# Self-attention loop of a fused decoder: VectorE's copies and row sums behind the maxima, ScalarE's squares, value copies and context copy ahead of the exponentials

## The chip, the cores and the metric

The kernel runs on one core of a Trainium2 chip. The core has five engines with a queue each, and they wait for each other by semaphores: TensorE (PE, with its weight loads shown as PEld), VectorE (DVE), ScalarE (ACT), GpSimd (POOL) and SyncE (SP), which issues the transfers. The metric is the device time of one execution in microseconds (us); the median of several runs is given.

## The reference, cut to what matters

The program is a two-layer decoder in float32: six sublayers, each followed by a residual sum and a layer norm. The change lies in the fourth, self-attention with 32 heads of 16 columns, over 2 batches of 256 rows:

```python
qkv = hidden_states @ w_attn + b_attn
scores = jnp.einsum('bqhd,bkhd->bhqk', q, k) * SCALE      # SCALE = 1 / 16
bias = slopes[:, None, None] * rel[None, :, :]            # rel = key position - query position
scores = jnp.where(causal[None, None], scores + bias[None], -jnp.inf)
attn = jax.nn.softmax(scores, axis=-1)
out = jnp.einsum('bhqk,bkhd->bqhd', attn, v).reshape(B, S, HIDDEN)
```

The fifth sublayer is a cross-attention whose keys and values come from a context of 2 x 512 rows that nothing before it changes: `k = ctx @ k_proj_w.T` (8 heads of 128 columns, each row scaled by its root mean square) and `v = ctx @ v_proj_w.T`. The kernel computes these keys and values inside the self-attention loop.

## The kernel before

Everything is written out engine by engine: each engine has a function that issues its instructions in a fixed order, and `wait_ge` on named semaphores ties them together. No scheduler moves anything, so the order in the code is the order in the queue.

The self-attention loop makes CT = 8 passes (`pe_body`, `dve_body`, `act_body`, `pool_body`, with pass number i); the first and the last are written apart, the six between them run in a hardware loop of two passes a turn. A pass handles four heads and has eight units u = 0 to 7, a unit being one head of one batch (query rows 0 to 127 against 128 keys, rows 128 to 255 against 256 keys, together KQ = 384 columns). In the same pass the context product for 128 rows of the context is made: keys in two halves of 512 columns at u = 0, 1 and u = 2, 3, values at u = 4, 5 and u = 6, 7, each unit taking six matmuls (L1548 to L1550; three matmuls for each product, since operands are split into a high and a low part).

What happens to one unit, and where:

- PE `scores(u)` (L1714, L1715) into bank 1 + u % 2. It waits until the maxima two units back are done.
- DVE `maxima(u)` (L1274, two instructions with an accumulator read each): score plus bias, negated, with the row minimum, so that -min is the row maximum.
- ACT `exponentials(u)` (L796, two with an accumulator read each): the exponential with the row sums into `zsum`.
- DVE `two_parts(u)` (L1236, L1238): the probabilities as a high and a low half-precision part, `phl`.
- PE `transpose_probs(u)` (L1684) two units later, at step u + 2, into a PSUM bank.
- `transposed_out(u)`, the copy of these transposes into `ptb`: on DVE for even u (L1243), on ACT for odd u (L784).
- PE `probs_values(u)`, the value product (P·V, L1699), at step u + 2 behind that step's six context matmuls. It waits for its `ptb`, and at steps 2 and 6 also for `rows_sum` of the two heads before (`pv_out`).

So at step u TensorE runs, in this order: the transposes of unit u - 2, the scores of unit u, six context matmuls, the value product of unit u - 2, and at some steps transposes that prepare others (stacked queries and keys L1674 at u = 0, 1, 5, 6; keys of the cross-attention L1740 at u = 4, 7). Where a step below is called "u", it is this step of TensorE; units u - 2 below zero are those of the pass before.

Beside them stand: DVE's `rows_sum` (L1248, the sum of three partial products of two heads out of PSUM, at u = 2 and 6), `rows_out` (L1255 to L1260, division by the row sums, three short instructions), `key_sum` (L1281, L1284) and `key_rows` (L1290), which scale the cross-attention's keys; ACT's `copy_stack` (L775 to L779: stacked queries and keys from PSUM, `qt`, `kza`, `kzb`), `key_square` (L803), `keys_out` and `values_out` (L809, L817: finished keys and values into `kf`, `vf`) and `context_high` (L733, the high part of the next context tile, to which POOL's `context_low`, L477, adds the low part). POOL also makes the bias (L560), the stacks (L531 to L544) and a power (L553) between `key_sum` and `key_rows`. The value half of the context product at u = 4 waits for `key_rows(0)`, since both use bank 6.

Of the kernel before, what the change touches and what calls it, by code (L numbers as in the profile page):

```python
# [41 lines left out]
def decoder_kernel(nc, x, ctx, ctxT, amask, w0T, m0T, qs, wfT, fbias, centT, asg,  # L42
                   waT, ba, wpT, bp, wqT, wkT, wvT, woT, nw, wbT, bb, raT, br, lb, const, out):
    with ExitStack() as st:
# [637 lines left out]
        def _(act):  # L682
# [98 lines left out]
            def transposed_out(i, u):  # L781

                act.wait_ge(pt_psum, i * 8 + u + 1)
                act.activation(ptb[:, 1, :], bank16f[4][:, 0:2 * KQ], ACT.Copy).then_inc(pt_odd, 1)  # L784

            def act_body(i, odd, first=False, last=False):
                def exponentials(u):
                    e, hd, b = u // 4, u // 2 % 2, u % 2
                    for q in range(2):
                        cols = slice(0, P) if q == 0 else slice(P, KQ)  # L790
                        z = e * 8 + (2 * b + q) * 2 + hd
                        act.wait_ge(mx_done, i * 16 + 2 * u + q + 1)
                        if u % 4 == 0 and q == 0 and not first:
                            act.wait_ge(o_out, i * 2 - 1 + e)
                        r = rowp[:, u % 2, cols]
                        act.activation(r, r, ACT.Exp, scale=-1.0, bias=nrm[:, 2 * (u % 2) + q:2 * (u % 2) + q + 1],  # L796
                                       accum_out=zsum[:, z:z + 1]).then_inc(ex_done, 1)

                def key_square(h):
                    act.wait_ge(kv_done, i * 4 + h + 1)  # L800
                    if h or not first:
                        act.wait_ge(k_sum, i * 2 + h)
                    act.activation(yb[:, 1, :], bank[6 + h][:], ACT.Square).then_inc(k_square, 1)  # L803

                def keys_out(h):
                    act.wait_ge(b0_full, i * 6 + (5 if h == 0 else 6 if last else 8))
                    if last:
                        act.wait_ge(kv_done, 4 * CT)
                    act.activation(kf[:, 4 * h:4 * h + 4, bass.ds(i * P, P)],  # L809
                                   bank[0][:].rearrange("p (g k) -> p g k", g=4), ACT.Copy, scale=wqk)\  # L810
                        .then_inc(b0_free, 1)

                def values_out(h):
                    act.wait_ge(kv_done, i * 4 + 3 + h)
                    if last:
                        act.wait_ge(sc_done, 8 * CT)
                    act.activation(vf[:, bass.ds(i, 1), h * D:(h + 1) * D], bank[6 + h][:].unsqueeze(1), ACT.Copy)\  # L817
                        .then_inc(v_out, 1)

                for u in range(8):  # L820
                    if u % 2 and u > 1:
                        transposed_out(i, u - 2)
                    elif u == 1 and not first:
                        transposed_out(i - 1, 7)
                    exponentials(u)
                    if u == 0:
                        copy_stack(i * 6 + 2, 0, 1)
                    if u == 1:
                        copy_stack(i * 6 + 3, 1, 1)
                    if u in (1, 3):  # L830
                        key_square(u // 2)
                    if u == 3 and not last:
                        context_high(i + 1, 1 - odd, first)
                    if u == 4 and not last:
                        keys_out(0)
                    if u == 5 and not last:
                        copy_stack(i * 6 + 5, 0, 0)
                    if u == 5 and not last:
                        values_out(0)
                    if u == 6 and not last:  # L840
                        copy_stack(i * 6 + 6, 1, 0)
                    if u >= 4 and last:
                        act.wait_ge(d_wp, 16)
                        act.activation(wph[:, u - 4, :], wpraw[:, u - 4, :], ACT.Copy).then_inc(wp_high, 1)
                if last:
                    keys_out(0)
                    values_out(0)
                keys_out(1)
                values_out(1)
# [152 lines left out]
        def _(dve):  # L1002
# [14 lines left out]
            last = {}  # L1017
# [212 lines left out]
            def two_parts(i, u):  # L1230

                dve.wait_ge(ex_done, i * 16 + 2 * u + 2)
                if not (isinstance(i, int) and i * 8 + u < 2):
                    dve.wait_ge(pt_psum, i * 8 + (u - 1))
                r = rowp[:, u % 2, :]
                dve.tensor_scalar(phl[:, u % 2, 0, :], r, PSCALE, None, ALU.mult).then_inc(ph_high, 1)  # L1236
                dve.wait_ge(ph_high, i * 8 + u + 1)
                dve.scalar_tensor_tensor(phl[:, u % 2, 1, :], r, PSCALE, phl[:, u % 2, 0, :], ALU.mult,  # L1238
                                         ALU.subtract).then_inc(phl_ready, 1)
# [25 lines left out]
            def dve_body(i, first=False):  # L1265
                def maxima(u):

                    dve.wait_ge(sc_done, i * 8 + u + 1)
                    if u % 2 == 0:
                        dve.wait_ge(bias_ready, i * 4 + u // 2 + 1)  # L1270
                    dve.sem_inc(dve_passed, 1)
                    for q in range(2):
                        cols = slice(0, P) if q == 0 else slice(P, KQ)
                        dve.tensor_tensor_reduce(rowp[:, u % 2, cols], bank[1 + u % 2][:, cols],  # L1274
                                                 bias[:, u // 2 % 2, cols], -1.0, 3e38, ALU.add, ALU.min,
                                                 nrm[:, 2 * (u % 2) + q:2 * (u % 2) + q + 1]).then_inc(mx_done, 1)
# [16 lines left out]
                        .then_inc(k_row, 1)  # L1293

                for u in range(8):
                    if u == 6:
                        rows_sum(i, 0)
                    if u == 2 and not first:
                        rows_sum(i - 1, 1)
                    if u:  # L1300
                        two_parts(i, u - 1)
                    elif not first:
                        two_parts(i - 1, 7)
                    if u % 2 == 0 and u:
                        transposed_out(i, u - 2)
                    elif u == 0 and not first:
                        transposed_out(i - 1, 6)
                    maxima(u)
                    if u in (2, 4):
                        key_sum(u // 2 - 1)  # L1310
                    if u == 6:
                        rows_out(i, 0)
                    if u == 2 and not first:
                        rows_out(i - 1, 1)
                    if u in (3, 5):
                        key_rows(u // 2 - 1)

            dve_body(0, first=True)
            with dve.Fori(0, CT // 2 - 1) as j:
# [712 lines left out]
```

## Time and profile before

| what | us |
|---|---|
| median of 3 runs (lowest, highest) | 846.86 (843.6, 847.99) |
| the profiled execution, its own time | 842.45 |
| its span, first to last instruction | 840.6 |
| PE busy | 745.4 (89%) |
| DVE busy | 648.6 (77%) |
| ACT busy | 474.6 (56%) |
| POOL busy | 343.9 (41%) |

The self-attention loop fills about 139 to 323 us of the span. The shares are averages over the whole program; for the loop its own stretch has to be asked for. A row of a timeline tells when an instruction began, how long it ran, its engine, line and tiles, and in brackets how long its engine had been idle before it and what ended the wait. Two instructions of DVE or ACT overlap a little at their ends, so the time that one costs its queue is read from start to start. Matmuls are pipelined, and their durations overlap in the same way.

### The profile page before, as it was taken

What the parts mean: (1) busy time and instruction counts of PE and PEld (TensorE: products, weight loads), DVE (VectorE), ACT (ScalarE), POOL (GpSimd) and SP (SyncE); (2) the same over time, 40 slices, a digit from 0 to 9 for tenths busy, and PEclk for the clock granted to TensorE, in tenths of its full rate; (3) what the DMA queues carried; (4) which work ended last, traced back from release to release, by engine and by line L of the source; (5) the groups of instructions that cost most, each with busy time, mean ns of one, the idle gap of its engine ahead of it and who ended that gap; (6) DMA issues with size and microseconds to landing.
All of it is one profiled execution on the core that took longest, in us unless ns stands there. A gap on an engine that the chain in (4) does not pass through costs nothing.

```text
span 840.6 us, 14998 instructions
## 1 busy us (share of the span) xinstructions
PE 745.4 (89%) x4637; PEld 621.3 (74%) x4639; DVE 648.6 (77%) x1662; ACT 474.6 (56%) x1081; POOL 343.9 (41%) x332
## 2 busy tenths in 40 slices
PE   4629597999999997779999999999999999999876
PEld 3318486777777775557888888888888888887765
DVE  5987733888888884767887978878789788788665
ACT  2332143877877874357657656666666665666410
POOL 1559255555544542543334422434144332423231
PEclk9868698999999998899999999999999999999988
DMA  8602110000000012102011101110111101020001
GB/s 308 233 9 92 59 54 0 14 14 14 2 11 12 12 51 88 50 1 65 36 51 51 39 12 50 50 50 0 50 50 50 50 0 50 0 100 27 13 1 50
DMA packets 21828, 39.36 MB, mean 47 GB/s; under 512 B 1760, under 2 KB 6368, under 8 KB 21792
## 3 DMA queue, kind: packets, MB, share of 16 engines
q1 hardware_dynamic: 21792, 38.91, 13.4%
q8 instruction: 19, 0.31, 0.1%
q14 instruction: 17, 0.14, 0.1%
HBM read 37.86 MB, written 1.05 MB: 46 GB/s over the span
## 4 chain that ended last, share of the span: by engine, by line
PE 64%; DVE 16%; ACT 7%; issue 6%; POOL 1%; DVEq 0%; POOLq 0%; ACTq 0%
PE bank L1548 17%; PE bank L1550 16%; PE bank L1549 16%; PE bank L1846 6%; DVE ptl L1388 2%; PE bank L1674 2%; ACT rowp L796 1%; PE bank L1684 1%; DVE rowp L1274 1%; ACT wqh L870 1%; PE bank L1817 1%; PE bank L1699 1%; DVE px L1373 1%; ACT px L908 1%; PE bank L1740 1%
## 5 line engine op out<-in xcount | busy, mean ns | idle before, releaser
L908 ACT ACTIVATE px<-px,small 128x512 f32<-128x512 f32 x128 | 91.5, 716 | 122.0 <-DVE small L1373 122.0
L614 POOL TENSOR_TENSOR wol<-stg,woh 128x512 fp32r<-128x512 f32 x32 | 40.5, 1294 | 117.9 <-ACT woh L876 117.9
L1388 DVE TENSOR_TENSOR ptl<-bank,pth 128x512 fp32r<-128x512 f32 x128 | 82.2, 683 | 8.1 <-ACT pth L914 7.0
L1373 DVE CUSTOM_DVE_ANT_0 px<-bank,mk 128x512 f32<-128x512 f32 x128 | 82.7, 682 | 0.9 <-PE bank L1550 0.9
L629 POOL TENSOR_TENSOR small<-small,half 128x4 f32<-128x4 f32 x32 | 36.1, 1128 | 110.7 <-DVE small L1353 110.6
L1548 PE MATMUL bank<-ptl,vh 128*128 128x256 f32 x256 | 74.8, 292 | 3.8 <-issue 1.9
L796 ACT ACTIVATE rowp<-rowp,nrm 128x128 f32<-128x128 f32 (+1 forms) x128 | 57.1, 447 | 34.7 <-DVE nrm L1274 33.9
L1549 PE MATMUL bank<-pth,vl 128*128 128x256 f32 x256 | 72.2, 282 | 0.0
L1550 PE MATMUL bank<-pth,vh 128*128 128x256 f32 x256 | 72.2, 282 | 0.0
L1846 PE MATMUL bank<-cst,px 128*128 128x128 f32 x512 | 70.1, 277 | 2.3 <-DVE px L1382 2.2
L914 ACT ACTIVATE pth<-bank 128x512 fp32r<-128x512 f32 x128 | 69.5, 597 | 2.3 <-PE bank L1846 1.4
L1382 DVE TENSOR_SCALAR px<-px,small 128x512 f32<-128x512 f32 x128 | 62.7, 490 | 4.5
L1846 PEld LDWEIGHTS bank<-cst,px 128*128 128x128 f32 x512 | 57.3, 142 | 6.9 <-DVE px L1382 4.3
L1393 DVE TENSOR_TENSOR otl<-bank,oth 128x256 fp32r<-128x256 f32 x64 | 27.0, 421 | 41.4 <-ACT oth L919 41.0
L1548 PE MATMUL bank<-kl,qth 128*128 128x512 f32 x128 | 56.2, 439 | 0.0
L1548 PEld LDWEIGHTS bank<-ptl,vh 128*128 128x128 f32 x256 | 48.6, 190 | 7.5 <-issue 6.3
L1548 PE MATMUL bank<-wql,xth 128*128 128x512 f32 x128 | 51.9, 405 | 2.4 <-ACT yb L893 1.7
L603 POOL TENSOR_TENSOR wql<-stg,wqh 128x512 fp32r<-128x512 f32 x32 | 43.8, 1402 | 22.2 <-ACT wqh L870 22.2
L1548 PE MATMUL bank<-wol,oth 128*128 128x512 f32 x128 | 50.4, 394 | 1.6 <-DVE xr L1398 1.6
L1549 PE MATMUL bank<-wqh,xtl 128*128 128x512 f32 x128 | 51.3, 400 | 0.0
L1550 PE MATMUL bank<-wqh,xth 128*128 128x512 f32 x128 | 51.1, 399 | 0.0
L1550 PE MATMUL bank<-kh,qth 128*128 128x512 f32 x128 | 50.7, 396 | 0.0
(281 smaller groups left out, 2276.0 us busy)
## 6 DMA issues: line engine op xcount, KB each, us to landing
stg<-in_wqT SPq DMA_DIRECT2D x8, 1024.0 KB, 5.5
stg<-in_woT SPq DMA_DIRECT2D x8, 1024.0 KB, 5.0
waraw<-in_waT SPq DMA_DIRECT2D x1, 3072.0 KB, 15.6
ctxn<-in_ctx SPq DMA_DIRECT2D x2, 1024.0 KB, 14.4
ctr<-in_ctxT SPq DMA_DIRECT2D x8, 256.0 KB, 2.6
wkraw<-in_wkT SPq DMA_DIRECT2D x1, 2048.0 KB, 7.9
wvraw<-in_wvT SPq DMA_DIRECT2D x1, 2048.0 KB, 7.8
m<-in_m0T SPq DMA_DIRECT2D x1, 1024.0 KB, 5.6
```

Source lines behind the costliest of these rows:

```text
L603: pool.tensor_tensor(wql[:, c, :], stg[:, c, :], wqh[:, c, :].bitcast(F32), ALU.subtract)\
L614: pool.tensor_tensor(wol[:, j, :], stg[:, j, :], woh[:, j, :].bitcast(F32), ALU.subtract)\
L796: act.activation(r, r, ACT.Exp, scale=-1.0, bias=nrm[:, 2 * (u % 2) + q:2 * (u % 2) + q + 1], accum_out=zsum[:, z:z + 1]).then_inc(ex_done, 1)
L908: act.activation(px[k][:], px[k][:], ACT.Exp, scale=-1.0, bias=xmx[:, k:k + 1], accum_out=xz[:, k:k + 1]).then_inc(s_exp, 1)
L914: act.activation(pth[:, :, q * P:(q + 1) * P], bank[2 + q][:].rearrange("p (k q) -> p k q", q=P), ACT.Copy).then_inc(p_high, 1)
L1373: dve.tensor_tensor_reduce(px[k][:], bank[at_bank + q][:], mk[:, q, :], -1.0, 3e38, ALU.add, ALU.min, xmx[:, k:k + 1]).then_inc(s_max, 1)
L1382: dve.tensor_scalar(px[k][:], px[k][:], xzi[:, k:k + 1], None, ALU.mult).then_inc(p_norm, 1)
L1388: dve.tensor_tensor(ptl[:, :, cols], bank[2 + q][:].rearrange("p (k q) -> p k q", q=P), pth[:, :, cols].bitcast(F32), ALU.subtract).then_i ...
L1548: pe.matmul(into, lh, rl, start=first, stop=False)
L1549: pe.matmul(into, ll, rh, start=False, stop=False)
L1550: return pe.matmul(into, lh, rh, start=False, stop=last)
L1846: ins = pe.transpose(bank[2 + q][:, n * P:(n + 1) * P], px[k][:, n * P:(n + 1) * P], ident)
```

## The change

Only the order in the loop changes, and no instruction is added or removed. On DVE `maxima(u)` moves ahead of `rows_sum` and of the copy `transposed_out`, and `rows_out` moves one unit later. On ACT `key_square`, `values_out` and `context_high` are written at other places among the exponentials.

```diff
@@ ACT, act_body
                     elif u == 1 and not first:
                         transposed_out(i - 1, 7)
+                    if u in (2, 4):
+                        key_square(u // 2 - 1)
+                    if u == 6 and not last:
+                        values_out(0)
                     exponentials(u)
                     if u == 0:
                         copy_stack(i * 6 + 2, 0, 1)
                     if u == 1:
                         copy_stack(i * 6 + 3, 1, 1)
-                    if u in (1, 3):
-                        key_square(u // 2)
-                    if u == 3 and not last:
+                    if u == 2 and not last:
                         context_high(i + 1, 1 - odd, first)
                     if u == 4 and not last:
                         keys_out(0)
                     if u == 5 and not last:
                         copy_stack(i * 6 + 5, 0, 0)
-                    if u == 5 and not last:
-                        values_out(0)
                     if u == 6 and not last:
                         copy_stack(i * 6 + 6, 1, 0)
@@ DVE, dve_body
                 for u in range(8):
+                    if u:
+                        two_parts(i, u - 1)
+                    elif not first:
+                        two_parts(i - 1, 7)
+                    maxima(u)
                     if u == 6:
                         rows_sum(i, 0)
                     if u == 2 and not first:
                         rows_sum(i - 1, 1)
-                    if u:
-                        two_parts(i, u - 1)
-                    elif not first:
-                        two_parts(i - 1, 7)
                     if u % 2 == 0 and u:
                         transposed_out(i, u - 2)
                     elif u == 0 and not first:
                         transposed_out(i - 1, 6)
-                    maxima(u)
                     if u in (2, 4):
                         key_sum(u // 2 - 1)
-                    if u == 6:
-                        rows_out(i, 0)
-                    if u == 2 and not first:
-                        rows_out(i - 1, 1)
                     if u in (3, 5):
                         key_rows(u // 2 - 1)
+                    if u == 7:
+                        rows_out(i, 0)
+                    if u == 3 and not first:
+                        rows_out(i - 1, 1)
```

What stands in DVE's queue at u = 2 in the loop, before. L1248 is the row sum, L1236 and L1238 the two parts, L1243 the copy, L1274 the maxima; register and semaphore rows stand between.

```order
L1248 TENSOR_REDUCE orow<-bank 128x128
L1232 REGISTER_ALU
L1236 TENSOR_SCALAR phl<-rowp 128x384
L1238 SCALAR_TENSOR_TENSOR phl<-rowp,phl 128x384
L1243 COPY ptb<-bank 128x768
L1268 REGISTER_ALU
L1270 REGISTER_ALU
L1274 ISA rowp,nrm<-bank,bias 128x128
L1274 ISA nrm 128x1
L1274 ISA rowp,nrm<-bank,bias 128x256
L1274 ISA nrm 128x1
```

The same place after the change:

```order
L1236 TENSOR_SCALAR phl<-rowp 128x384
L1238 SCALAR_TENSOR_TENSOR phl<-rowp,phl 128x384
L1268 REGISTER_ALU
L1270 REGISTER_ALU
L1274 ISA rowp,nrm<-bank,bias 128x128
L1274 ISA nrm 128x1
L1274 ISA rowp,nrm<-bank,bias 128x256
L1274 ISA nrm 128x1
L1248 TENSOR_REDUCE orow<-bank 128x128
L1243 COPY ptb<-bank 128x768
```

The maxima went ahead of the copy, and the row sum from the front to a place between them; at u = 6 it is the same, and at u = 0 and 4 the same without the row sum.

In ACT's queue one instruction changes its place in a pass. The piece of the difference in the first pass, u = 2 to 4 (L796 exponentials, L784 odd copy, L803 key square, L733 context copy):

```order
 L796 ACTIVATE rowp,nrm<-rowp,nrm 128x128
 L796 ACTIVATE rowp,nrm<-rowp,nrm 128x256
-L784 ACTIVATE ptb<-bank 128x768
-L796 ACTIVATE rowp,nrm<-rowp,nrm 128x128
-L796 ACTIVATE rowp,nrm<-rowp,nrm 128x256
-L803 ACTIVATE yb<-bank 128x512
 L733 ACTIVATE cth_110<-ctr_108 128x4x128
+L784 ACTIVATE ptb<-bank 128x768
+L796 ACTIVATE rowp,nrm<-rowp,nrm 128x128
+L796 ACTIVATE rowp,nrm<-rowp,nrm 128x256
+L803 ACTIVATE yb<-bank 128x512
```

The context copy went ahead of the odd copy, the exponentials of u = 3 and the key square. The other pieces of ACT's difference, in the two passes of the loop's turn, are of the same kind; key squares and value copies keep their neighbours. The queues of PE and POOL are the same before and after.

## Rows read from the trace of the kernel before

**Rows 1.** Stretches: length, busy us of PE, PEld, DVE, ACT, POOL, granted clock.

```profile
144.90:322.30 177.40, 165.78 (x1420) 131.11 (x1420) 151.38 (x513) 138.29 (x382) 90.58 (x113) 1.00 0.06 17
208.14:230.67 22.53, 21.42 (x185) 17.10 (x185) 19.15 (x66) 17.87 (x49) 11.34 (x15) 1.00 0.04 12
...
322.40:325.70 3.30, 2.82 (x28) 2.36 (x27) 0.56 (x1) 2.19 (x4) 0.75 (x1) 0.50 0.97 369
```

**Rows 2.** Timeline of PE: scores and value products of one pass, then the loop's end.

```profile
208.60 0.33 PE L1715 MATMUL bank<-kza,qt 128*128 128x256 f32 x1
...
210.17 0.35 PE L1699 MATMUL bank<-v,ptb 128*128 x6
...
215.64 0.32 PE L1699 MATMUL bank<-v,ptb 128*128 x6
...
217.80 0.32 PE L1699 MATMUL bank<-v,ptb 128*128 x6
218.58 0.51 PE L1684 MATMUL bank<-idh,phl 128*128 128x128 f16 x6 [0.46 <-DVE phl L1238]
...
219.74 0.50 PE L1548 MATMUL bank<-wvl,cth 128*128 128x512 f32 x1 [0.35 <-DVE yb L1290]
...
221.50 0.34 PE L1699 MATMUL bank<-v,ptb 128*128 x6
...
226.88 0.32 PE L1699 MATMUL bank<-v,ptb 128*128 x6
...
322.27 1.01 PE L1740 MATMUL bank<-cst,yb 128*128 128x128 f32 x4 [1.86 <-ACT kf L809]
```

**Rows 3.** Timeline of DVE at u = 0: two parts, then the copy.

```profile
207.97 0.98 DVE L1236 TENSOR_SCALAR phl<-rowp 128x384 f16<-128x384 f32 x1 [1.32 <-ACT rowp L796]
...
209.46 0.55 DVE L1243 COPY ptb<-bank 128x768 f16<-128x768 f16 x1
```

**Rows 4.** Timeline of DVE, u = 2 to u = 4 of the same pass.

```profile
214.78 0.54 DVE L1243 COPY ptb<-bank 128x768 f16<-128x768 f16 x1
215.25 0.27 DVE L1274 CUSTOM_DVE_ANT_0 rowp<-bank,bias 128x128 f32<-128x128 f32 x1
...
215.80 0.67 DVE L1281 TENSOR_REDUCE nrm<-yb 128x4 f32<-128x512 f32 x1
...
216.58 0.17 DVE L1255 TENSOR_SCALAR nrm<-nrm 128x8 f32<-128x8 f32 x1
...
217.36 0.35 DVE L1236 TENSOR_SCALAR phl<-rowp 128x384 f16<-128x384 f32 x1
...
218.45 0.28 DVE L1274 CUSTOM_DVE_ANT_0 rowp<-bank,bias 128x128 f32<-128x128 f32 x1
...
219.79 0.51 DVE L1236 TENSOR_SCALAR phl<-rowp 128x384 f16<-128x384 f32 x1
...
220.81 0.55 DVE L1243 COPY ptb<-bank 128x768 f16<-128x768 f16 x1
```

**Rows 5.** Timeline of DVE at u = 6: row sum, two parts, copy.

```profile
224.75 0.55 DVE L1248 TENSOR_REDUCE orow<-bank 128x128 f32<-128x384 f32 x1
225.21 0.35 DVE L1236 TENSOR_SCALAR phl<-rowp 128x384 f16<-128x384 f32 x1
...
226.07 0.55 DVE L1243 COPY ptb<-bank 128x768 f16<-128x768 f16 x1
```

**Rows 6.** Timeline of ACT: first exponential of u = 3, last read of u = 5.

```profile
218.77 0.40 ACT L796 ACTIVATE rowp<-rowp,nrm 128x128 f32<-128x128 f32 x1 [1.52 <-DVE nrm L1274]
...
220.14 0.62 ACT L733 ACTIVATE cth<-ctr 128x512 fp32r<-128x512 f32 x1
...
224.72 0.19 ACT L796 ACTIVATION_READ_ACCUMULATOR rowp<-rowp,nrm 128x1 f32 x1
```

**Rows 7.** Timeline of POOL: bias beside u = 0, low part of the context.

```profile
207.91 0.83 POOL L560 TENSOR_TENSOR bias<-cst 128x384 f32<-128x384 f32 x1
...
220.84 1.28 POOL L477 TENSOR_TENSOR ctl<-ctr,cth 128x512 fp32r<-128x512 f32 x1 [0.75 <-ACT cth L733]
```

## The prediction, made before the changed kernel had run

> **What bounds the kernel now.** I read the table by stretch first [rows 1]: over the whole self-attention loop TensorE is at full clock, and one pass of the loop takes 22.53 us. There are eight passes, each of eight units u = 0 to 7; a pass runs from the first probability transpose of u = 0 to that of the next pass. Then TensorE's timeline, from one value product (L1699, P·V) to the next [rows 2]. An undisturbed unit is the one from 215.64 to 217.80: 2.16 us, matmul behind matmul. The unit after it takes 221.50 - 217.80 = 3.70 us, so it loses 1.54 us, in three places: the transposes wait for DVE's two parts (218.58), the value half of the context product waits for DVE's key rows (219.74), and the value product waits for DVE's copy out of PSUM (221.50). The rest of the pass is nearly tight. So the loop is TensorE's own work plus what DVE hands over late, and what matters is when each hand-over ends against the moment that TensorE gets there.
>
> The hand-over that the change delays is the even copy `ptb` (L1243), which the value product at u = 0, 2, 4 and 6 waits for. Its margin is read by holding the copy's end against the product's start [rows 2 to 5]. Where TensorE visibly waits (the copy from 220.81 + 0.55 = 221.36, product 221.50) the hand-over takes 0.14 us. At u = 0: the copy ends 210.01, product 210.17, margin 0.02. At u = 2: 215.32 and 215.64, margin 0.18. At u = 4: none, it waits. At u = 6: 226.62 and 226.88, margin 0.12. All four copies are on the path or within 0.2 us of it.
>
> **The change part by part.**
>
> *ACT: almost nothing moves.* As the two queues show, key squares and value copies already stood directly ahead of the exponentials, so their new place in the text is the same place in ACT's queue. Only the context copy L733 moves, ahead of the odd copy, one pair of exponentials and the key square. It lasts 0.62 us and lands in a gap of 1.52 us in which ACT waits for the maxima of u = 3 [rows 6]: cost 0, and at most its own 0.62 us a pass if that cover were gone. Its follower on POOL is the low part of the context (1.28 us [rows 7]), which can start earlier then. SyncE's transfers keep their releasers, PE's and POOL's queues are unchanged.
>
> *DVE at u = 0.* The maxima cost the queue 215.80 - 215.25 = 0.55 us [rows 4]. They now stand ahead of the copy, which directly follows the two parts [rows 3]. The scores they need are ready in time (208.60 + 0.33 = 208.93, two parts done 209.46), so they start at once and the copy starts 0.55 later. Margin 0.02: **+0.55 us**. The exponentials come earlier by the copy's time in the queue, but ACT's next task, the copies of the stacked queries and keys, waits for TensorE's stack transposes, and those stand behind the late product in TensorE's queue. Passes 1 to 7: 7 x 0.55 = 3.85.
>
> *DVE at u = 2 to 4.* Maxima (0.55) and row sum (225.21 - 224.75 = 0.46 [rows 5]) go ahead of the copy of u = 2, so its product, which had 0.18, stalls by some 0.7 to 0.8. That isn't the sum, since TensorE waits again later in the same pass. What counts is the copy of u = 4, the last of the three waits above. Its chain on DVE is [rows 4]: key sum, two parts (217.36), maxima (218.45), key rows, two parts (219.79), copy (220.81). Today the row output stands ahead of the first two parts (216.58 to 217.36, 0.78 us); it moves behind the key rows. The first part of the chain gains what the second loses, and the second two parts begin at about 219.8 to 220.0 again. Then the maxima go ahead of the copy: +0.55. Between 0.2 (both two parts, 1.09 and 1.02 us in these rows, running at the 0.86 of [rows 5]) and 1.2 (one more of them as slow as at 207.97, 1.49 us until the copy [rows 3]) I take **+0.6**, nearest to the rows as they stand. The waits at 218.58 and 219.74 vanish, but only because TensorE then comes later, and the copy swallows them. Eight passes: 8 x 0.6 = 4.8.
>
> What decides between those ends is POOL. The two parts at 207.97 took 0.98 us in their first half, beside POOL's bias at 207.91 [rows 3, 7], where the one at 225.21 took 0.35. The Trainium skill (SBUF — State Buffer, Who interferes with whom) says that a VectorE instruction with two SBUF inputs, or in a two-port mode, and a GpSimd instruction exclude each other for the whole instruction. The trace agrees in direction, 0.98 against 0.35 us; by that rule the earlier context low part on POOL could block the two parts of u = 4 and the sum would go to the upper end, 1.2 a pass.
>
> *DVE at u = 6.* The row sum goes from ahead of the two parts to behind the maxima. The exponentials ended at 224.72 + 0.19 = 224.91 [rows 6], so two parts can begin near 225.03 and gain 0.18. Then 0.86 for them, 0.55 maxima, 0.46 row sum: the copy starts at 226.90 instead of 226.07, +0.83, less the margin 0.12: **+0.7**, with 0.55 as the low end if the row sum were hidden. Passes 0 to 6 (in the last, TensorE waits 1.86 us for ACT shortly after, 322.27 [rows 2], which covers it): 7 x 0.7 = 4.9. The row output at u = 7 falls into DVE's wait for the exponentials: 0.
>
> *Sum:* 3.85 + 4.8 + 4.9 = 13.55 us. With the low ends 7 x 0.55 + 8 x 0.2 + 7 x 0.55 = 9.3; with the high end of the middle term 3.85 + 9.6 + 4.9 = 18.4. The profiled execution took 842.45 us (span 840.6), so 856.0 there; on the median 846.86 it is 860.4. The four times before average 845.2, which gives 858.8: I forecast **859**, with 852 to 866 as its own range.
>
> **The rivals.**
>
> *Faster: the three waits of 1.54 us vanish and nothing takes their place.* For it: the maxima do come earlier at every even unit, and two of those waits are ends of chains that begin at maxima. It decides at one point: DVE has to be free when the scores land. From their end at 208.93 to P·V at 210.17 TensorE is busy for 1.24 us; maxima 0.55, copy 0.55 and hand-over 0.14 make 1.24 too. It just fits if DVE starts at once. Against it: at u = 0 DVE gets free 209.46 - 208.93 = 0.53 us late, and at u = 2 and 6 a row sum of 0.46 comes on top. Price: -1.54 x 8 = -12.3, on 846.86 some 835.
>
> *No change: the early exponentials are worth it.* If the copies of the stacked queries and keys on ACT waited for exponentials and not for TensorE, terms one and three would give back 0.55 each, 7 x 1.1 = 7.7, and with the middle term at 0.2 the sum is 13.55 - 7.7 - 3.2 = 2.7: 849.5 on the median. Against: the stacks stand behind the delayed products in TensorE's queue.
>
> *Slower still: the clock falls in the loop.* TensorE's clock was full through the loop, with gaps of up to half a microsecond marked in it, and half (1.2 of 2.4 GHz) in the stretch from 322.40, right behind the wait of 1.86 us that ends at 322.27 [rows 1, 2]. The change makes more and longer gaps, of 0.5 to 1 us each. If one such stretch of 3.3 us at half clock came in each pass, 1.65 us are lost each time: 859 + 8 x 1.65 = 872. Against: no gap foreseen is as long as 1.86. The Trainium skill (TensorE: Matmul & The Clock Gate, A second HAM failure mode: psum-queue depth-cycling) describes frequent short idles between groups of matmuls that make the clock swing. By that rule 872 is the time; in this trace the loop's short waits did not do it, the clock is 1.00 there.
>
> *The change doesn't do what it says:* true of ACT, as said; its part is priced at 0.
>
> **How the numbers follow.** Forecast 0.73, faster 0.09, no change 0.12, clock 0.06. A measurement of this kernel can tell about 0.5%, 4.2 us, from no change. 835 is faster; 849.5 is within; the forecast's own range and 872 are slower: 0.09, 0.12, 0.79. The range goes down to 847, which takes in most of the no-change case, and up to 869, past the high end 846.86 + 18.4 = 865 and half way into the clock case; left out are the faster case and the outer parts of those two, not over 0.2.
>
> **What would show it.** Right: the pass grows from 22.5 to some 24.4 us; before the products of u = 0, 2, 4, 6 TensorE waits for L1243 with 0.5 to 1 us each; the waits for the two parts of u = 2 and for the key rows are gone; the granted clock stays 1.00. Wrong: P·V starts without a wait behind the maxima, so that DVE was free earlier than I take it to be; or the second two parts of the middle chain begin well before 219.8 in pass time, so that the row output didn't cost what it saved; or the clock shows 0.5 inside the loop. If POOL's collisions with the two parts move, the middle term moves with them.

## The result, and the profile after

The changed kernel takes **872.59 us** (870.12 to 874.84, four runs), the kernel before beside it 845.23 (842.04 to 847.99): a ratio of 1.0324 [1.0274, 1.0374], some 27 us more. The forecast was 859, the range ended at 869. The direction was foreseen, the size was not: 27.4 us where 13.55 were forecast, about twice as much. The profiled execution took 874.84 us with a span of 873.0.

TensorE's waits in the changed loop (who waited, for whom: us in total, times, longest):

```profile
PE bank L1699 <- DVE ptb L1243: 29.4, 30, 2.5
PE bank L1699 <- ACT ptb L784: 1.2, 6, 0.2
```

The same view of the loop before:

```profile
PE bank L1684 <- DVE phl L1238: 2.7, 6, 0.5
PE bank L1548 <- DVE yb L1290: 2.5, 7, 0.4
PE bank L1699 <- DVE ptb L1243: 1.9, 3, 1.2
PE bank L1699 <- ACT ptb L784: 1.5, 7, 0.3
```

The waits for the two parts and for the key rows are gone, 5.2 us, and the wait of the value product for DVE's copy has grown by 27.5 us. A pass that answers to the one in [rows 1], and the stretches behind two of the longest waits (length, busy us of PE, PEld, DVE, ACT, POOL, granted clock):

```profile
247.69:274.05 26.36, 21.83 (x187) 17.02 (x184) 20.96 (x66) 17.96 (x50) 11.77 (x16) 1.00 0.03 10
...
208.60:212.00 3.40, 3.40 (x21) 3.14 (x21) 2.24 (x9) 1.86 (x5) 1.14 (x1) 0.50 0.00 0
...
290.50:293.90 3.40, 3.40 (x16) 3.02 (x16) 2.36 (x9) 2.29 (x6) 1.56 (x2) 0.50 0.00 0
```

This pass takes 26.36 us instead of 22.53, where some 24.4 were forecast, at full clock all the same. Four of the eight passes also have one stretch of some 3.4 us at half clock, from 208.6, 235.9, 290.5 and 317.8; before, there was none between 144.90 and 322.30 [rows 1]. TensorE's value products of the pass (compare [rows 2]):

```profile
250.41 0.35 PE L1699 MATMUL bank<-v,ptb 128*128 x6 [0.55 <-DVE ptb L1243]
...
256.65 0.34 PE L1699 MATMUL bank<-v,ptb 128*128 x6 [0.61 <-DVE ptb L1243]
...
263.85 0.34 PE L1699 MATMUL bank<-v,ptb 128*128 x6 [2.53 <-DVE ptb L1243]
...
270.01 0.34 PE L1699 MATMUL bank<-v,ptb 128*128 x6 [0.64 <-DVE ptb L1243]
```

They are the products of u = 0, 2, 4 and 6. Three of the four waits are as long as was forecast (0.5 to 1 us). The one at u = 4 is not, and DVE's timeline ahead of it says why (compare [rows 4] from 216.58 on):

```profile
256.42 0.68 DVE L1281 TENSOR_REDUCE nrm<-yb 128x4 f32<-128x512 f32 x1
...
259.33 0.49 DVE L1255 TENSOR_SCALAR nrm<-nrm 128x8 f32<-128x8 f32 x1
...
260.29 0.44 DVE L1260 TENSOR_TENSOR ao<-orow,nrm 128x128 f32 x1 [0.22 <-DVE nrm L1257]
260.66 1.43 DVE L1236 TENSOR_SCALAR phl<-rowp 128x384 f16<-128x384 f32 x1
262.12 0.56 DVE L1238 SCALAR_TENSOR_TENSOR phl<-rowp,phl 128x384 f16<-128x384 f32 x1
262.60 0.28 DVE L1274 CUSTOM_DVE_ANT_0 rowp<-bank,bias 128x128 f32<-128x128 f32 x1
...
263.15 0.55 DVE L1243 COPY ptb<-bank 128x768 f16<-128x768 f16 x1
```

And POOL beside it (compare [rows 7]):

```profile
259.07 0.73 POOL L544 TENSOR_TENSOR sk<-kr,sk 128x256 fp32r<-128x256 f32 x1 [0.19 <-POOL sk L541]
259.76 0.83 POOL L560 TENSOR_TENSOR bias<-cst 128x384 f32<-128x384 f32 x1
260.54 1.33 POOL L477 TENSOR_TENSOR ctl<-ctr,cth 128x512 fp32r<-128x512 f32 x1
```

Two things stand on DVE that were not there before. The row output runs beside POOL's stack subtraction (L544) and bias (L560) and costs the queue 260.66 - 259.33 = 1.33 us instead of 0.78. Then the two parts begin 0.12 us behind POOL's low part of the context, and their first half takes 1.43 us instead of 0.51: it ends 0.22 us after POOL's instruction (262.09 and 261.87). From there to the maxima the queue has lost 0.92 us more (262.60 - 260.66 = 1.94 against 220.81 - 219.79 = 1.02). With the maxima's own 0.55 in front of the copy these are 0.55 + 0.55 + 0.92 = 2.02 us. Some of it is won ahead of the first two parts, where the row output no longer stands. From the start of the key sum (L1281) to the start of the copy it is 220.81 - 215.80 = 5.01 us before [rows 4] and 263.15 - 256.42 = 6.73 now, 1.72 more. The wait at u = 4, which the row of before does not even mark, is 2.53.

So the theory after the result had three parts: the order itself costs what was forecast, POOL's low part makes the cost at u = 4 far larger, and the clock falls behind the long wait that comes of it. Its rivals: the ACT edit alone made the collision; the row output's new place made it; the clock is the whole excess.

### The profile page after: what moved, and what is told of

It is laid out like the page before. It is cut to its first block, busy times and chain, and to the rows that moved or that the text cites. A ratio compares the mean times of both kernels' runs of the same rounds, so it can differ in the third digit from the quotient of the medians.

```text
span 873.0 us, 14998 instructions
## 1 busy us (share of the span) xinstructions
PE 759.0 (87%) x4637; PEld 630.5 (72%) x4639; DVE 658.4 (75%) x1662; ACT 475.5 (54%) x1081; POOL 342.8 (39%) x332
## 4 chain that ended last, share of the span: by engine, by line
PE 62%; DVE 18%; issue 7%; ACT 6%; POOL 1%; DVEq 0%; POOLq 0%; ACTq 0%
PE bank L1548 16%; PE bank L1550 15%; PE bank L1549 15%; PE bank L1846 6%; PE bank L1674 2%; DVE rowp L1274 2%; DVE phl L1236 2%; PE bank L1684 2%; DVE ptb L1243 2%; DVE ptl L1388 2%; PE bank L1699 2%; ACT wqh L870 1%; PE bank L1817 1%; ACT rowp L796 1%; ACT px L908 1%
## 5 line engine op out<-in xcount | busy, mean ns | idle before, releaser
L1548 PE MATMUL bank<-ptl,vh 128*128 128x256 f32 x256 | 74.8, 292 | 3.5 <-issue 1.9
L796 ACT ACTIVATE rowp<-rowp,nrm 128x128 f32<-128x128 f32 (+1 forms) x128 | 57.0, 448 | 28.7 <-DVE nrm L1274 28.0
L1550 PE MATMUL bank<-pth,vh 128*128 128x256 f32 x256 | 72.2, 282 | 0.0
L1274 DVE CUSTOM_DVE_ANT_0 rowp<-bank,bias 128x128 f32<-128x128 f32 (+1 forms) x128 | 40.6, 354 | 30.2 <-PE bank L1715 29.7
L1548 PE MATMUL bank<-kl,qth 128*128 128x512 f32 x128 | 56.2, 439 | 0.0
L1699 PEld LDWEIGHTS bank<-v,ptb 128*128 128x128 f16 x384 | 14.8, 97 | 55.3 <-issue 45.9
L1548 PEld LDWEIGHTS bank<-ptl,vh 128*128 128x128 f32 x256 | 48.6, 190 | 7.4 <-issue 6.2
L1548 PE MATMUL bank<-wql,xth 128*128 128x512 f32 x128 | 52.0, 406 | 2.0 <-DVE xtl L1014 1.1
L1548 PE MATMUL bank<-wol,oth 128*128 128x512 f32 x128 | 50.4, 394 | 1.6 <-DVE xr L1398 1.6
```

The costliest lines, as they stand in the source:

```text
L1548: pe.matmul(into, lh, rl, start=first, stop=False)
L1550: return pe.matmul(into, lh, rh, start=False, stop=last)
```

## The experiments

The expectations count some waits from product to product, with what lies behind the wait: 2.7 us for the wait of 2.53 at u = 4, 0.77 for that of 0.61 at u = 2. Where an edit adds lines, the numbers of later lines shift: L1701 in e6, e9 and e10 is the value product L1699, L1686 in e10 the transposes L1684, L1550 in e9 the context product L1548, and L478, L1238 and L1240 in e12 are L477, L1236 and L1238.

### Which half of the change makes the collision: e1 and e2

e1 is the changed kernel with ACT's queue put back to the old order, the context copy behind the key square and ahead of the exponentials of u = 4:

```diff
+                    if u == 4 and not last:
+                        context_high(i + 1, 1 - odd, first)
...
-                    if u == 2 and not last:
-                        context_high(i + 1, 1 - odd, first)
```

> The changed DVE order, with ACT's queue as it was before: the context copy stands behind the key square again. Collision theory (the early context copy lets POOL's low part run into DVE's two parts at u = 4, which made the copy there 2.7 us late): the first half of these two parts takes about 0.5 instead of 1.4 us, TensorE's wait for the copy at u = 4 falls to 1.0 to 1.5 us, the clock stays full in the loop, time 857 to 862. Row-output theory (the row output moved in front of these two parts makes them late): nothing changes, 868 to 873. Clock theory (DVE's order alone makes waits long enough for the clock to fall): half clock still shows in some passes, 864 or more.

Measured: 871.09 us, 1.0333 [1.0278, 1.0387], no better than the whole change. The timelines of POOL and of DVE show why:

```profile
204.13 0.83 POOL L560 TENSOR_TENSOR bias<-cst 128x384 f32<-128x384 f32 x1
204.97 1.28 POOL L477 TENSOR_TENSOR ctl<-ctr,cth 128x512 fp32r<-128x512 f32 x1
```

```profile
203.70 0.50 DVE L1255 TENSOR_SCALAR nrm<-nrm 128x8 f32<-128x8 f32 x1
...
205.03 1.44 DVE L1236 TENSOR_SCALAR phl<-rowp 128x384 f16<-128x384 f32 x1
```

With ACT's old queue the low part still starts right behind the bias, without the wait of 0.75 us for the context copy that it had in [rows 7], and the row output has moved the two parts into it. DVE's order alone makes the collision. That the early ACT copy was the culprit, without which there is none, is out.

e2 is the reverse, the kernel before with ACT's move alone:

```diff
-                    if u == 3 and not last:
+                    if u == 2 and not last:
                         context_high(i + 1, 1 - odd, first)
```

> DVE's order as before, with the changed queue of ACT: the context copy ahead of the odd copy. Collision theory: POOL's low part starts right behind its bias, some 0.7 us earlier, and holds up the two parts or the row output at u = 4 by 0.4 to 1.0 us a pass, 848 to 853. Row-output theory and clock theory: nothing, 845.

Measured: 848.02 us, 1.0042 [1.0018, 1.0067], so this edit, priced at nothing, costs some 3.5 us by itself (1.5 to 5.7 by the interval). Its POOL and DVE at u = 4, and the value product:

```profile
221.59 1.41 POOL L477 TENSOR_TENSOR ctl<-ctr,cth 128x512 fp32r<-128x512 f32 x1
```

```profile
221.89 1.53 DVE L1238 SCALAR_TENSOR_TENSOR phl<-rowp,phl 128x384 f16<-128x384 f32 x1
```

```profile
224.03 0.34 PE L1699 MATMUL bank<-v,ptb 128*128 x6 [1.08 <-DVE ptb L1243]
```

Here the low part meets the second half of the two parts, 1.53 us. Either half of the change suffices for a collision, and the two costs do not add up.

### Taking the collision away: e3

The changed kernel with the low part behind the next key power in POOL's queue, so that it starts later:

```diff
                 head_bias(i * 4 + 3, 1)
+                key_power(i, 1)
                 if not last:
                     context_low(i + 1, 1 - odd)
-                key_power(i, 1)
```

> The changed kernel, with POOL's low part of the context put behind the second key power, so that it cannot run beside the two parts at u = 4 however early ACT's copy comes. Collision theory: as with ACT's queue put back, 856 to 862, first half of these two parts 0.4 to 0.6 us, no half clock in the loop. Row-output theory and clock theory: 868 to 873.

Measured: 857.98 us, 1.0176 [1.0122, 1.0229], 15 us less than the changed kernel. The two parts at u = 4, the product behind them, and the loop's stretch with its clock:

```profile
253.38 0.35 DVE L1236 TENSOR_SCALAR phl<-rowp 128x384 f16<-128x384 f32 x1
```

```profile
255.48 0.34 PE L1699 MATMUL bank<-v,ptb 128*128 x6 [1.45 <-DVE ptb L1243]
```

```profile
148.00:325.00 177.00, 152.33 (x1290) 119.15 (x1288) 142.25 (x463) 126.37 (x347) 79.48 (x103) 1.00 0.05 16
```

Without the collision the two parts are short again, the wait is 1.45 us and the clock stays full. DVE's chain from the key sum to the copy at u = 4 shows the same:

```profile
249.14 0.68 DVE L1281 TENSOR_REDUCE nrm<-yb 128x4 f32<-128x512 f32 x1
...
254.79 0.55 DVE L1243 COPY ptb<-bank 128x768 f16<-128x768 f16 x1
```

It takes 5.65 us, 0.64 more than before, against 1.72 more in the changed kernel. This is close to the kernel that the forecast of 859 described. It isn't free of POOL altogether: the low part now stands ahead of the bias of u = 6, which so comes to lie beside the two parts there (0.84 us for their first half, begun 0.20 us behind the bias at 258.59). What this run saved is therefore rather too small than too large for the collision at u = 4.

### Was it the row output's place: e4

The changed kernel with the row output back at u = 2 and 6:

```diff
                         key_sum(u // 2 - 1)
+                    if u == 6:
+                        rows_out(i, 0)
+                    if u == 2 and not first:
+                        rows_out(i - 1, 1)
                     if u in (3, 5):
                         key_rows(u // 2 - 1)
-                    if u == 7:
-                        rows_out(i, 0)
-                    if u == 3 and not first:
-                        rows_out(i - 1, 1)
```

> The changed kernel, with the row output back at u = 2 and 6 behind the key sum. Row-output theory: the two parts at u = 4 begin with the exponentials again, their wait falls, 858 to 863. Collision theory: POOL's low part still meets the two parts, 867 to 874.

Measured: 869.38 us, 1.0306 [1.0243, 1.0368]. The two parts at u = 4 begin earlier, at 232.72, and get caught all the same, in their second half:

```profile
232.72 0.51 DVE L1236 TENSOR_SCALAR phl<-rowp 128x384 f16<-128x384 f32 x1
233.26 1.53 DVE L1238 SCALAR_TENSOR_TENSOR phl<-rowp,phl 128x384 f16<-128x384 f32 x1
```

```profile
232.97 1.41 POOL L477 TENSOR_TENSOR ctl<-ctr,cth 128x512 fp32r<-128x512 f32 x1
```

With ACT's early copy in place the row output decides which half is hit, not whether one is. The wait at u = 4 is shorter than in the changed kernel, 1.64 us, and the clock falls in one pass only; in the passes at full clock it takes 26.2 us a pass all the same, like the changed kernel.

```profile
235.96 0.34 PE L1699 MATMUL bank<-v,ptb 128*128 x6 [1.64 <-DVE ptb L1243]
```

Part of what the shorter wait gives is lost again ahead of it, where the wait for the key rows (0.36 us a pass) is back.

### What the clock costs: e5

The changed kernel with 16 useless transposes for TensorE ahead of the value product of u = 4, which fill its wait (the output does not use them):

```diff
+                    if u == 4:
+                        for _ in range(16):
+                            pe.transpose(bank[5][:, KQ:KQ + P], ident, ident)
                     if u >= 2:
                         probs_values(i, u - 2)
```

> The changed kernel, with 16 transposes of the identity into an unused part of bank 5 ahead of the value product at u = 4: some 1.75 us of useless work for TensorE inside its wait of 2.7 us. If the half clock in the loop comes from that wait, it goes, and with it what it cost: four stretches of 3.4 us at half speed are at most 6.8 us, so 865 to 869. If the clock falls for another reason, or costs nothing since TensorE waits anyway, 871 to 874.

Measured: 866.88 us, 1.0273 [1.0237, 1.0310]. The loop's stretch, and the filled wait:

```profile
148.00:340.00 192.00, 174.06 (x1494) 140.57 (x1492) 154.04 (x488) 132.16 (x362) 84.20 (x108) 1.00 0.05 14
```

```profile
232.32 1.91 PE L1752 MATMUL bank<-cst 128*128 128x128 f32 x16
...
235.03 0.34 PE L1699 MATMUL bank<-v,ptb 128*128 x6 [0.79 <-DVE ptb L1243]
```

TensorE still waits for the copy, but is busy in between, and the clock stays full. What is left to the clock is 1.0324 - 1.0273 = 0.51%, 4.3 us; the two intervals overlap, so this size is loose. The changed kernel's own passes give it closer. From one late product of u = 4 to the next (182.18, 208.50, 236.28, 263.85, 290.09, 317.97) a pass takes 26.32 and 26.24 us where the clock stays full, and 27.78, 27.57 and 27.88 us behind the falls: 1.46 us more, which for four falls makes 5.8 us. The rival that the clock is the whole excess of some 13 us over the forecast is out.

### The terms of the sum: e6 and e7

e6 is e3 with DVE's old order at u = 2 (row sum, two parts, copy, maxima):

```diff
+                    if u == 2 and not first:
+                        rows_sum(i - 1, 1)
...
+                    if u == 2:
+                        transposed_out(i, 0)
                     maxima(u)
...
```

> The kernel with POOL's low part moved back (858 us), but with the old order of DVE at u = 2 alone (row sum, two parts, copy, maxima). The step of the prediction that the delay at u = 2 is swallowed by the copy of u = 4: the wait at u = 2 goes from 0.77 to 0, the wait at u = 4 grows by about as much, to 2.2 us or more, time 856 to 860 (or more, if the clock falls behind the longer wait). The rival that each wait adds by itself: 858 less 8 x 0.77, 852.

Measured: 858.34 us, 1.0175 [1.0138, 1.0212], the same as e3 (1.0176). The products of u = 2 and u = 4:

```profile
248.95 0.32 PE L1701 MATMUL bank<-v,ptb 128*128 x6
...
255.43 0.34 PE L1701 MATMUL bank<-v,ptb 128*128 x6 [1.62 <-DVE ptb L1243]
```

The wait at u = 2 is gone, and the medians show nothing won, but they can't tell less than some 5 us here. The passes can: from one product of u = 4 to the next it is 25.00 us (180.42 to 305.43, five passes), in e3 25.39 (179.29 to 306.25). The wait at u = 4 grew by 0.17 us only, so of the 0.77 about half is swallowed and 0.39 a pass is won. The prediction's step holds in part.

e7 is the kernel before with the new order at u = 0 and u = 6 alone:

```diff
-                    if u == 6:
-                        rows_sum(i, 0)
...
-                    if u % 2 == 0 and u:
+                    if u in (2, 4):
                         transposed_out(i, u - 2)
+                    maxima(u)
+                    if u == 6:
+                        rows_sum(i, 0)
+                        transposed_out(i, 4)
                     elif u == 0 and not first:
                         transposed_out(i - 1, 6)
-                    maxima(u)
...
```

> The kernel before with the new DVE order at u = 0 and u = 6 alone (maxima ahead of the copy, at u = 6 the row sum behind them, the row output at u = 7), the rest of DVE and all of ACT as before. By the prediction's terms 7 x 0.55 + 7 x 0.7 = 8.75 on 844.5: 852 to 855. If the early exponentials give it back: 845 to 849.

Measured: 852.87 us against 844.01, 1.0105 [1.0070, 1.0140], 8.9 us (5.9 to 11.8 by the interval); the prediction's two terms were 3.85 + 4.9 = 8.75.

### Looking for a better order: e8 to e12

e8 asks whether the row output is better placed at u = 4, between the copy and the maxima of the kernel before:

```diff
                         transposed_out(i - 1, 6)
+                    if u == 4 and not first:
+                        rows_out(i - 1, 1)
                     maxima(u)
...
-                    if u == 6:
-                        rows_out(i, 0)
-                    if u == 2 and not first:
-                        rows_out(i - 1, 1)
...
+                    if u == 7:
+                        rows_out(i, 0)
```

> The kernel before with the row output moved alone, from u = 2 behind the copy at u = 4 (ahead of the maxima there), and from u = 6 to u = 7. It then no longer stands ahead of the two parts of unit 2. If those set the chain to the copy at u = 4, the wait for them (0.6 us) goes and a pass gains 0.4 to 0.7 us: 839 to 842. If POOL's bias then meets the next two parts, the gain is lost: 843 to 848.

Measured: 851.64 us, 1.0083 [1.0058, 1.0109]. The maxima of u = 4 come later, so ACT's exponentials do too, and its odd copy behind them:

```profile
249.71 0.34 PE L1699 MATMUL bank<-v,ptb 128*128 x6 [0.58 <-DVE ptb L1243]
...
253.79 0.34 PE L1699 MATMUL bank<-v,ptb 128*128 x6 [1.21 <-ACT ptb L784]
```

This run also shows why DVE's order alone lets the low part start earlier (e1). ACT's queue and the rest of DVE's are as before; only the row output no longer stands between the key sum and the maxima of u = 3. These maxima, the exponentials and the context copy behind them come earlier against POOL, whose own chain starts from the key sum. The copy (247.86 to 248.48) ends ahead of POOL's bias (248.68), and the low part starts right behind the bias:

```profile
248.65 1.58 POOL L477 TENSOR_TENSOR ctl<-ctr,cth 128x512 fp32r<-128x512 f32 x1
```

In e7, which leaves the row output at u = 2, the low part waits 0.76 us for the copy, as in [rows 7].

e9 goes the other way from the change: at u = 4 the copy goes to the front, ahead of the two parts.

```diff
+                    if u == 4:
+                        transposed_out(i, 2)
                     if u:
                         two_parts(i, u - 1)
                     elif not first:
                         two_parts(i - 1, 7)
-                    if u % 2 == 0 and u:
+                    if u in (2, 6):
                         transposed_out(i, u - 2)
```

> The kernel before with one swap the other way: at u = 4 DVE's copy stands ahead of the two parts, in the gap in which these wait for the exponentials, so that TensorE's wait of 0.27 us for it goes (with the tail behind it some 0.35 us a pass). The two parts there end later but have over a microsecond until TensorE transposes them. 841 to 842.5 on 844.3. If the delayed maxima and exponentials cost it again: 844 to 847.

Measured: **841.23 us** against 844.72, 0.9958 [0.9938, 0.9978]: it beats both kernels. DVE and TensorE at u = 4:

```profile
223.43 0.54 DVE L1243 COPY ptb<-bank 128x768 f16<-128x768 f16 x1
223.90 0.35 DVE L1236 TENSOR_SCALAR phl<-rowp 128x384 f16<-128x384 f32 x1
```

```profile
223.57 0.50 PE L1550 MATMUL bank<-wvl,cth 128*128 128x512 f32 x1 [0.36 <-DVE yb L1290]
...
225.07 0.32 PE L1701 MATMUL bank<-v,ptb 128*128 x6
```

The copy's input is ready when DVE gets there, and the product has no wait left.

e10 puts the row output behind e9's early copy as well, to shorten the chain ahead of the key rows:

```diff
                     if u == 4:
                         transposed_out(i, 2)
+                    if u == 4 and not first:
+                        rows_out(i - 1, 1)
...
-                    if u == 2 and not first:
-                        rows_out(i - 1, 1)
```

> As the run before, and the row output moved from u = 2 to u = 4, between copy and two parts. The two parts of unit 2 then end some 0.6 us earlier and TensorE's waits for them and for the key rows shrink by about 0.6 us a pass, if the later two parts, maxima and exponentials of u = 4 don't hold up the odd copy on ACT: 838 to 842. If they do, as the row output at u = 4 did: 848 to 853.

Measured: 848.50 us, 1.0053 [1.0029, 1.0078]. The time returns as a wait for the two parts:

```profile
PE bank L1686 <- DVE phl L1238: 7.5, 7, 1.2
PE bank L1701 <- ACT ptb L784: 4.7, 15, 0.5
```

e11 is e2 with the low part behind the second key power, as in e3:

```diff
+                key_power(i, 1)
                 if not last:
                     context_low(i + 1, 1 - odd)
-                key_power(i, 1)
```

> DVE's order as before, ACT's early context copy, and POOL's low part behind the second key power. If the early copy costs only through POOL's low part beside the two parts, the 3 us of the run with ACT's change alone go away: 843 to 845.5. If the copy's place on ACT costs by itself, or the late low part meets other instructions of DVE: 847 to 849.

Measured: 849.18 us, 1.0052 [1.0028, 1.0077]. The u = 4 wait of 1.08 us is gone, but the price of e2 is not (1.0042): the low part pushes POOL's bias against the two parts of u = 6 (0.99 us for their first half, begun 0.05 us behind the bias at 226.77, instead of the 0.35 of [rows 5]), and that product waits.

```profile
229.01 0.34 PE L1699 MATMUL bank<-v,ptb 128*128 x6 [0.33 <-DVE ptb L1243]
```

e12 is the changed kernel with the low part cut into four instructions of a quarter each:

```diff
-                pool.tensor_tensor(ctl[n], ctr[n], cth[n].bitcast(F32), ALU.subtract).then_inc(ctx_split, 1)
+                for c in range(C):
+                    ins = pool.tensor_tensor(ctl[n][:, c, :], ctr[n][:, c, :], cth[n][:, c, :].bitcast(F32), ALU.subtract)
+                ins.then_inc(ctx_split, 1)
```

> The changed kernel, with POOL's low part of the context as four instructions of a quarter each (some 0.35 us) instead of one of 1.3 us, at the same place. If a POOL instruction holds up DVE's two parts until it has ended, DVE waits for one quarter: the first half of the two parts at u = 4 takes 0.4 to 0.8 us instead of 1.43, its second half is held up by about a quarter too, the wait for the copy at u = 4 falls to 1.6 to 2.2 us, the clock falls in fewer passes or none, 859 to 866. If it is the total work on POOL beside them that slows DVE: 869 to 874.

Measured: 866.13 us, 1.0221 [1.0165, 1.0277], less than the changed kernel's 1.0324 though the intervals touch. DVE and POOL:

```profile
258.00 0.61 DVE L1238 TENSOR_SCALAR phl<-rowp 128x384 f16<-128x384 f32 x1
258.65 0.69 DVE L1240 SCALAR_TENSOR_TENSOR phl<-rowp,phl 128x384 f16<-128x384 f32 x1
```

```profile
257.89 2.18 POOL L478 TENSOR_TENSOR ctl<-ctr,cth 128x128 fp32r<-128x128 f32 x4
```

DVE gets in between the quarters: 1.30 us for both halves instead of 1.99, while POOL takes 2.18 instead of 1.33. The wait at u = 4 falls to 1.85 us, the clock falls in two passes instead of four, and a pass at full clock takes 25.6 us, against 26.3 in the changed kernel.

## Why the prediction was wrong, point by point

Where the 27.4 us come from, by differences of the ratios on 845 us, and by the passes. The intervals reach 0.35 to 0.55% to each side, so by the medians the first row is a size to within 3 us and the others to within some 5 us. The passes are steadier. The mean of five, from one product of u = 4 to the next in the profiled execution, is 22.72 us before (175.98 to 289.60), 24.19 in e7 (179.01 to 299.97), 25.39 in e3 (179.29 to 306.25) and 26.31 in e5 (182.47 to 314.01). The fourth column takes their differences for the six passes of the hardware loop; its sum, 27.3 us, leaves out the first and the last pass.

| part | worked out from | us by the medians | us by six passes | forecast |
|---|---|---|---|---|
| copies of u = 0 and u = 6 behind the maxima | e7 against before | 8.9 | 6 x 1.47 = 8.8 | 8.75 |
| middle of the pass, without collision at u = 4 | e3 against e7 | 6.0 | 6 x 1.20 = 7.2 | 4.8 |
| POOL's low part against the two parts | e5 against e3 | 8.2 | 6 x 0.92 = 5.5 | 0 taken |
| clock | changed kernel against e5 | 4.3 | 4 x 1.46 = 5.8 | 0 taken |

- **The reading of the margins** stood: the pass was tight at every even copy, what stands in front of one delays its product, and the waits of u = 0, 2 and 6 came out at 0.55, 0.61 and 0.64 us. The waits for the two parts and the key rows vanished. That 8.75 met 8.9 so closely is partly luck: a pass lost 1.47 us, where the terms had 0.55 + 0.7 = 1.25. The wait at u = 2 was swallowed by half (e6).
- **"Cost 0"** for the context copy failed. By itself the move costs 3.5 us (e2), some 0.5 us in each of the seven passes that have it. That is within "at most its own 0.62 us a pass", but not for the reason given: the copy itself fitted ACT's gap, and its follower on POOL ran into the two parts. In the whole change it adds nothing that can be measured, since DVE's order alone makes the collision (e1, 1.0333 against 1.0324).
- **"Between 0.2 and 1.2 I take +0.6"** is the step that failed most, and the upper end with it: the middle cost 26.31 - 24.19 = 2.1 us a pass. The prediction named this collision as what decides between the ends, and took the value without it. Its sum for DVE's own chain came out, with luck in its parts: without the collision the chain from the key sum to the copy grew by 0.64 us (e3), though the row output cost 253.38 - 252.05 = 1.33 us there and not 0.78; with the collision it grew by 1.72. That e3 still lost 1.20 a pass and not 0.6 fits the 0.39 that were not swallowed from u = 2 (e6) and the bias beside the two parts of u = 6; this last share, some 0.2, is not shown by itself. The upper end came from two parts of 0.98 us beside the bias [rows 3]; beside the low part they take 1.43, and the row output, moved beside L544 and the bias, 0.55 us more. The Trainium skill (SBUF — State Buffer, Who interferes with whom) says that the one to start first keeps the shared ports for its whole instruction and the other is blocked. The trace agrees in the main, with POOL 0.12 us ahead and DVE's instruction ending 0.22 us behind it, though alone it takes 0.35. Worked through, that rule gives what is left of the low part as the price, up to 1.3 us, and not the 0.6 us by which the bias had lengthened the first half.
- **"No gap foreseen is as long as 1.86"** followed from the +0.6. With the collision the gap was 2.5 us, and the clock fell in four passes. The two cases had been given chances as if they were apart, 0.06 for the clock, though the one brings the other. That the clock rival's price was 872 is a coincidence: the clock costs 4.3 to 5.8 us of it. Its picture, many short gaps, isn't what happened: e3 has four waits of 0.2 to 1.45 us for the copies in a pass and stays at 1.00. The loop before, too, had more than the "up to half a microsecond" that was read: one wait of 1.20 us at 317.64, in the last pass, at full clock. The Trainium skill (TensorE: Matmul & The Clock Gate, A second HAM failure mode: psum-queue depth-cycling) describes a clock that swings with frequent short idles; no run here shows that, e3 and e5 hold 1.00 with theirs.
- **The rival "faster"** fails at the point that the prediction named for it: DVE is not free when the scores land. **"No change"** fails too: e7 loses the full 8.9 us, nothing is given back.

## What to carry to other kernels

Before an instruction is moved, read how much later its consumer would have noticed: the copy's end plus the hand-over (0.14 us here) against the consumer's start; e9, which moves the one copy that was late forwards, gained, where the change, which moved the tight ones backwards, lost. Then look, for every moved instruction and for its follower on the next engine, at what the neighbouring engine runs at its new time, and take the length of that neighbour as the price if they can block each other. A wait that grows past those which the trace shows at full clock is to be priced with the half clock behind it, not as a case apart.

## What was not expected of the hardware

DVE's short instructions beside POOL's stretch too: the 128x8 multiply of the row output takes 0.49 us where POOL's L544 began 0.26 us ahead of it, and ends 0.02 us behind that; it took 0.17 us at 216.58, with POOL idle [rows 4]. The copy out of PSUM does not: before, it took 0.54 us at 152.53, in the first pass, though the low part had begun at 152.15, and 0.55 where nothing of POOL ran beside it [rows 3]. And an instruction of 1.33 us held up one of 0.35 that started 0.12 us later for all the rest of its time, while one cut into quarters let DVE in between (1.30 us for both halves in e12 instead of 1.99). The clock fell behind the wait at u = 4 in some of the passes and not in others whose wait was as long: of the six passes in the middle, behind 2.5 us in four (the changed kernel) or five (e1), behind 1.85 us in two (e12), behind 1.64 us in one (e4) and in none (e6), behind 1.45 us in none (e3). It is no yes or no that can be read from the wait's length alone; what else decides was not tried.
